# A loop of two pipelined steps, written out into 26 steps with constant waits

## The edit

The hardware loop over j from 2 to 14 becomes a Python loop, so that the two bodies are emitted 13 times on each of the five instruction streams. `j` is then a number, and with it every wait's value and every DMA's address.

```diff
             body(Step(1, 1, 3), True, True, True, True)
-            with eng.Fori(2, BLOCKS - 1) as j:
+            for j in range(2, BLOCKS - 1):
                 for u in range(2):
                     body(Step(j, u, 4 + u), True, True, True, True)
             j = BLOCKS - 1
```

## What the kernel has to compute

```python
xn = layernorm(x)
xs = roll(xn, 1, axis=1)
g, r, k, v = [(m * xn + (1 - m) * xs) @ W.T + b for m, W, b in ...]   # 512 -> 512 each
acc_t = exp(-exp(w)) * acc_(t-1) + k_t * v_t                          # along the 8192 tokens
rw = r * (acc + u * k * v)
x1 = x + layernorm((sigmoid(g) * layernorm_per_head(rw)) @ Wo.T + bo)
xf = layernorm(x1)
cluster = argmax(curve(xf @ cluster_sigs.T)); tile = argmax(curve(xf @ sigs.T) within cluster)
comp = tanh(gelu(xf @ w1 + b1) @ w2 + b2)
y = layernorm(xf + spline(comp, tables[tile]) * directions[tile]) * gamma + beta
out = x1 + layernorm(y)
```

## Baseline

| | us |
|---|---|
| time, median of 3 runs (lowest to highest) | 2817.08 (2797.34 to 2822.93) |
| the profiled execution's own time | 2813.55 |
| its span | 2811.7 |
| TensorE matmul busy | 2625.1 (93%) |
| VectorE busy | 2222.9 (79%) |
| ScalarE busy | 1825.3 (65%) |
| GpSimd busy | 668.2 (24%) |
| mean granted TensorE clock | 0.956 of full speed |

### One profiled run, no edit

One profiled execution on the slowest core, in us unless ns is written; L12 is line 12 of the kernel. 1 busy time (PEld: TensorE's weight loads), 2 busy tenths in 40 slices (PEclk: granted clock), 3 DMA queues, 4 the chain that ended last, 5 costly groups with the idle time before them and its releaser, 6 DMA issues.

```text
span 2811.7 us, 40540 instructions
## 1 busy us (share of the span) xinstructions
PE 2625.1 (93%) x12356; PEld 2076.9 (74%) x12356; DVE 2222.9 (79%) x4125; ACT 1825.3 (65%) x3735; POOL 668.2 (24%) x496
## 2 busy tenths in 40 slices
PE   5799999999999999999999999999999999999974
PEld 4577787777787777787777877777777777877753
DVE  6579888688887878868688887879878788688864
ACT  5466776576776667657576766666766676666554
POOL 2111222221222221222212222212222221222221
PEclk9899999899999999989899999999999999999986
DMA  7334443343443433434344434334434343434310
GB/s 267 134 121 150 150 152 133 116 139 135 150 152 118 149 117 138 150 107 156 112 138 147 153 129 137 135 130 141 163 123 147 122 143 125 149 123 147 120 60 30
DMA packets 93653, 380.20 MB, mean 135 GB/s; under 512 B 7058, under 2 KB 7698, under 8 KB 60948
## 3 DMA queue, kind: packets, MB, share of 16 engines
q1 hardware_dynamic: 93460, 378.41, 39.3%
HBM read 336.44 MB, written 41.94 MB: 135 GB/s over the span
## 4 chain that ended last, share of the span: by engine, by line
PE 53%; DVE 30%; issue 10%; ACT 5%; POOL 1%; DVEq 0%; DMA 0%; ACTq 0%; SPq 0%; POOLq 0%
PE proj_ps L935 12%; PE proj_ps L936 11%; PE proj_ps L937 11%; DVE raw_mix L1201 4%; PE turn_ps L895 4%; PE head_ps L958 3%; DVE mix_lo L1208 3%; DVE va L1234 2%; PE head_ps L1094 2%; PE head_ps L1096 2%; PE head_ps L1095 2%; DVE dx L1186 2%; DVE tg L1248 2%; DVE x L1276 2%; ACT mix_hi L586 2%
## 5 line engine op out<-in xcount | busy, mean ns | idle before, releaser
L935 PE MATMUL proj_ps<-mix_hi,w_slot 128*128 128x512 f32 x2048 | 869.3, 424 | 23.4 <-POOL mix_lo L480 10.3
L936 PE MATMUL proj_ps<-mix_lo,w_slot 128*128 128x512 f32 x2048 | 818.5, 400 | 0.0
L937 PE MATMUL proj_ps<-mix_hi,w_slot 128*128 128x512 f32 x2048 | 818.2, 400 | 0.0
L487 POOL TENSOR_TENSOR head_rs<-head_ve,mhalf 128x64 f32<-128x64 f32 x32 | 337.6, 10549 | 1045.4 <-DVE head_ve L1252 1045.4
L935 PEld LDWEIGHTS proj_ps<-mix_hi,w_slot 128*128 128x128 f32 x2048 | 392.0, 191 | 114.3 <-DVE va L1234 20.7
L937 PEld LDWEIGHTS proj_ps<-mix_hi,w_slot 128*128 128x128 f32 x2048 | 390.2, 191 | 95.2
L936 PEld LDWEIGHTS proj_ps<-mix_lo,w_slot 128*128 128x128 f32 x2048 | 392.2, 192 | 81.7 <-issue 7.9
L1201 DVE SCALAR_TENSOR_TENSOR raw_mix<-dx,vec,xnT 128x512 f32<-128x512 f32 x512 | 354.8, 751 | 5.9 <-POOL mix_lo L480 2.3
L586 ACT ACTIVATE mix_hi<-raw_mix 128x1024 fp32r<-128x1024 f32 x256 | 266.1, 1052 | 91.3 <-DVE raw_mix L1201 86.4
L1208 DVE TENSOR_TENSOR mix_lo<-raw_mix,mix_hi 128x1024 fp32r<-128x1024 f32 x252 | 297.2, 1221 | 26.3 <-ACT mix_hi L586 25.3
L958 PE MATMUL head_ps<-va,cst 128*128 128x512 f32 x256 | 147.0, 704 | 95.9 <-DVE tg L1241 84.5
(11 more groups left out here) (184 smaller groups left out, 5079.1 us busy)
## 6 DMA issues: line engine op xcount, KB each, us to landing
w_slot<-w_stream SPq DMA_DIRECT2D x250, 1024.0 KB, 5.0
xa<-x SPq DMA_DIRECT2D x32, 1024.0 KB, 5.3
x<-x SPq DMA_DIRECT2D x32, 1024.0 KB, 5.3
out<-x SPq DMA_DIRECT2D x32, 1024.0 KB, 8.4
w_stream<-w_slot SPq DMA_DIRECT2D x2, 2048.0 KB, 9.5
w_plain<-w_proj SPq DMA_DIRECT2D x3, 1024.0 KB, 7.3
w_stream<-o_hi SPq DMA_DIRECT2D x2, 1024.0 KB, 4.5
w_stream<-o_lo SPq DMA_DIRECT2D x2, 1024.0 KB, 5.0
```

Of the source, the lines that this page charges most:

```text
L487: pool.tensor_tensor(head_rs[:].rearrange("p g h -> p (g h)"), head_ve[:], mhalf[:], ALU.pow).then_inc(head_rs_done, 1)
L935: pe.matmul(proj_ps[m][:], weight[:, m, 0, cols], hi, start=(c == 0), stop=False)
L936: pe.matmul(proj_ps[m][:], weight[:, m, 0, cols], lo, start=False, stop=False)
L937: last = pe.matmul(proj_ps[m][:], weight[:, m, 1, cols], hi, start=False, stop=(c == C - 1))
```

## Expected

TensorE sets the pace in the loop, VectorE at each step's head. Removing 12 turns at 8.9 us each, 106 us, takes 2817 us to about 2711; predicted 2710 us, range 2692 to 2745.

## On the chip

Change in run time: -3.9%.

| | before | after |
|---|---|---|
| time, median (lowest to highest), us | 2813.82 (2797.34 to 2822.93), 4 runs | 2702.20 (2701.29 to 2703.51), 4 runs |
| span of the profiled execution, us | 2811.7 | 2700.8 |
| mean granted TensorE clock | 0.956 | 0.981 |
| TensorE matmul busy, us | 2625.1 | 2561.0 |
| VectorE busy, us | 2222.9 | 2221.8 |

The ratio is 0.961, with a 95% interval of 0.9564 to 0.9656: 3.9% faster. VectorE does the same work in the same time, and TensorE does the same 12356 matmuls in 64 us less.

The account below looks back on a forecast made before the run.

Parts of the forecast that it names:

- The sum: Over the loop's 24 intervals: 2040.65 us against 1934 us at 80.6 us each, so 12 turns cost 106 us.
- The gaps alone: VectorE's standstill at the 12 turns only: 12 x 3.5 = 42 us, giving 2775 us if the rest is lost.
- The price beyond the gap: Behind a turn, TensorE's four centering matmuls take 3.75 us, where they take 1.96 us inside an iteration.
- What the gap is: VectorE's 3.53 us ahead of the opening product at a turn: branch, register work and first instructions' fetch, all going away.
- The rival: Longer program stalls VectorE at every step's head: 231 us over 26 steps, some 2940 us; slower by over 1%: 0.03.
- The small term: In every step, constants in place of registers give 0.1 to 0.2 us, under 5 us in all.

Follow-up runs that it names:

- held: Against the kernel after (all streams written out): one extra VectorE reduction of about 3.4 us in the 12 steps where the loop used to turn; 2819.04 us, median of ten runs.

## Review

### Why the prediction was right

**The main cause.** The kernel became 3.9% faster because VectorE no longer stands still for 3.5 us at each of the loop's 12 turns, and TensorE, which waits for it there, no longer comes back at half clock. With VectorE alone written out, and the other four streams left in the loop, the kernel took 2701.98 us, the whole gain (2702.20 with all five); with all but VectorE written out it took 2846.09 us in one run, none of it.

**The sum.** The prediction took one instruction that each step issues once, read 80.6 us a step where no turn lay between, and put the other 106 us of the loop down to its 12 turns, 8.9 us each. Measured, the 24 intervals between the second loop step and the last became 108.3 us shorter (2040.65 to 1932.39 us), and the time came to 2702 us against 2710 us. Of these 8 us, about 3.5 lie in the base (the sum started from the median of 2817 us, the rows came from an execution of 2813.55 us), 2.0 in the stretch and 2.6 outside it. Reading the price as a difference between steps with and without the event took in what followed behind the gap as well. The gaps alone, 42.4 us in VectorE's waits, would have given 2775 us. That the 106 us came so close was in part luck, since a turn's price differs from one execution to the next: with all but VectorE written out, the same reading gives 136 us for VectorE's 12 turns.

**The price beyond the gap.** It said that TensorE comes back slower from the longer wait, and left open why. It is TensorE's clock. In the looped kernel the granted clock reads 0.50 (1.2 GHz) behind a turn, and 0.96 of full speed over the 24 intervals; it is 1.00 (2.4 GHz) there after the change, and the same 9267 matmuls are busy for 61.5 us less. That is the larger part of the 108.3 us; the other 46.8 us are idle time of TensorE. An extra VectorE operation of 3.40 us at the places of the 12 turns, with all streams written out, brought the time back to 2819.04 us (2795.66 to 2840.91 in ten runs), so the loop isn't needed for the excess. One of half the length, 1.73 us, shows it within one run: behind nearly the same wait of 2.7 us, the step lost 1.5 us where the clock stayed at 1.00, 2.9 us where it was at half for about 3 us, and 10.9 us where it stayed at half for some 20 us. The Trainium skill's page "TensorE: Matmul & The Clock Gate" (section "HAM oscillation — how this bites in real kernels") describes such a matmul stream that starts again at the low clock after each wait for data. The trace agrees behind all 12 turns, with waits for VectorE of 4.85 to 5.08 us in place of a DMA, but not behind each of the waits of 2.7 us, where the clock stayed up in four of 12.

**What the gap is.** The prediction put it down to "the branch, the register work and the fetch of the first instructions" together. They can be told apart. An empty loop of two turns at the same 12 places, with branches and a loop register but a target that was just run, cost 0.3 us each. At a turn of the long loop VectorE executes no instruction at all for 3.33 to 3.57 us behind the branch, by the trace's records, and behind the same branch where it isn't taken the next one comes after 0.07 us. So nearly all of the gap is a wait behind the branch that leads back over the whole body. Over the 24 intervals the instruction queue q14 moved 144 packets of about 8 KB in the looped kernel, 109 with VectorE alone in the loop and 67 with all streams written out, so VectorE's turns bring 42 packets more, 3.5 each. That the gap is spent in waiting for these packets is inferred: they come with the gap and go with it, but no row names what an engine waits for there or what a packet holds. The Trainium skill says on "Runtime: NRT & Kernel Launch" (section "Instruction fetch mechanics") that a taken branch to code outside the small window of instructions held on chip must wait for a DMA to bring it, while straight code is brought ahead of time; the packets agree. The Trainium skill's page "Advanced Engine Details and Errata" (section "Control Flow Timing") gives about 0.05 to 0.11 us for a branch, and the 0.3 us of the empty loop, which runs two with register work, are of that order; the trace has these branches at 0.05 to 0.06 us each.

**The rival.** The strongest way to the other side was that a longer program stalls VectorE at the head of every step, for 2940 us. It doesn't: the 24 intervals are all between 80.51 and 80.53 us, though queue q8, which moved nothing in the loop from 700 us on, now brings 6 packets every two steps. The written-out steps at either end of the old kernel, at 80.46 us, had shown it.

**The small term.** Constants in place of registers were to give 0.1 to 0.2 us a step. Steps inside an iteration went from 80.63 to 80.52 us: 0.1 us. It came with VectorE alone written out too, whose 24 intervals average 80.53 us, so the other streams' constants aren't needed for it.

### What to carry to other kernels

At a hardware loop's turn, look in each engine's timeline for a gap before its first instruction that waits for nothing; only the engine whose gap the others wait for matters, and writing out that one alone may give all of it (2701.98 us here, with four of the five programs still short). Price such a gap by the step that holds it against one that doesn't, since a wait of TensorE of 4 to 5 us can cost matmuls at half clock for longer than the wait itself: 3.4 us of VectorE cost 8 to 10 us here. For the same reason, a short delay taken off the one point at which TensorE waits can be worth more than its length.

### What the runs showed of the hardware that was not expected

Waits of TensorE that agree to 0.03 us (2.68 to 2.71 us) in the same step of the same kernel had three prices, 1.5, 2.9 and 10.9 us, and these came in turn, each four times in 12. The length of a wait alone thus doesn't decide on the clock behind it; that they came in turn fits a dependence on where in time the wait falls, which no run tested.

This also sets how steady a kernel is. The written-out kernel's four runs lie within 2.2 us; those with a 3.4 us standstill every second step, by a turn or by a hold, spread over 26 us (before, 4 runs) and 45 us (held, 10 runs), with the work of each unchanged from run to run. Time and clock go together there: the held runs at 2840 us have a mean granted clock of 0.944, those at 2796 to 2800 us have 0.956 to 0.958.

TensorE, whose program is the longest by far, shows no gap at its own turn: it goes from the last matmuls of an iteration into the centering of the next without idle time, at 846.78 us as at 766.08 us inside the iteration, in the kernel before. VectorE stands still for 3.5 us and ScalarE for up to 2.2 us and then 1.1 us at theirs. Which queue serves which engine no row tells, but q8 is silent through the loop and busy once TensorE, with three others, is written out, which fits a TensorE that holds its whole iteration.
